# Layer 0's exponentials read the score bank head by head, and all steps stand in a new order

**Profile.** One profiled execution on the slowest core, in us unless ns is written; L12 is line 12 of the kernel. 1 busy time (PEld: TensorE's weight loads), 2 busy tenths in 40 slices (PEclk: granted clock), 3 DMA queues, 4 the chain that ended last, 5 costly groups with the idle time before them and its releaser, 6 DMA issues.

```text
span 201.2 us, 5251 instructions; the slowest of 8 cores (199.5 to 201.2 us)
## 1 busy us (share of the span) xinstructions
PE 189.1 (94%) x1840; PEld 159.7 (79%) x1840; DVE 164.2 (82%) x581; ACT 144.2 (72%) x401; POOL 80.7 (40%) x110
## 2 busy tenths in 40 slices
PE   7858999999999989899998999999999999999991
PEld 6747887899679987667685967877675999999990
DVE  1459999898999679989999889898892598769863
ACT  3366776856797505899769899969999477756752
POOL 3069313592252341620001200743313756958740
PEclk9999999999999999999999999999999999999999
DMA  5898000899914942004000000170405900391000
GB/s 109 176 226 184 2 5 3 95 153 270 203 23 110 192 136 105 0 0 119 3 2 0 3 0 0 28 249 3 156 7 123 297 0 0 54 325 48 3 28 26
DMA packets 11258, 17.43 MB, mean 87 GB/s; under 512 B 1632, under 2 KB 8416, under 8 KB 11232
## 3 DMA queue, kind: packets, MB, share of 16 engines
q1 hardware_dynamic: 11232, 17.10, 35.6%
HBM read 16.27 MB, written 0.82 MB: 85 GB/s over the span
## 4 chain that ended last, share of the span: by engine, by line
PE 66%; DVE 13%; ACT 8%; DMA 4%; POOL 4%; issue 2%; SPq 1%; DVEq 0%; ACTq 0%; POOLq 0%
PE shared L742 6%; PE shared L608 5%; ACT e L1011 5%; PE outs L727 4%; PE shared L610 4%; PE shared L609 4%; PE scores L799 4%; DMA ident_x<-in_ident_x 4%; PE turned L709 4%; PE turned L815 3%; PE outs L834 3%; DVE e L1155 3%; PE scores L685 2%; PE shared L767 2%; DVE e L1167 2%; PE turned L897 2%
## 5 line engine op out<-in xcount | busy, mean ns | idle before, releaser
L1011 ACT ACTIVATE e<-e,neg_max 128x256 f32<-128x256 f32 x64 | 31.6, 505 | 0.0
L974 ACT ACTIVATE pT<-turned 128x512 f32<-128x512 f32 (+1 forms) x48 | 25.9, 592 | 3.5 <-PE turned L815 3.2
L1386 POOL TENSOR_TENSOR h_lo<-pT,h_hi 128x256 fp32r<-128x256 f32 x31 | 22.4, 740 | 7.9 <-ACT h_hi L1056 7.7
L1155 DVE CUSTOM_DVE_ANT_0 e<-scores,bias 128x256 f32<-128x256 f32 x64 | 23.3, 419 | 2.4 <-PE scores L799 2.3
L608 PE MATMUL shared<-xT_hi,w_hi 128*128 128x256 f32 x64 | 20.0, 312 | 2.2 <-ACT kT L957 1.7
L1167 DVE TENSOR_SCALAR e<-e,inv_sum 128x256 f32<-128x256 f32 x64 | 19.9, 353 | 1.1
L799 PE MATMUL scores<-kT,qT 64*128 64x256 f32 x128 | 18.1, 401 | 0.9 <-DVE neg_max L1155 0.9
L1361 POOL TENSOR_TENSOR experts_lo<-raw,experts_hi 128x384 fp32r<-128x384 f32 x9 | 8.8, 1010 | 24.4 <-ACT experts_hi L943 24.4
L609 PE MATMUL shared<-xT_lo,w_hi 128*128 128x256 f32 x64 | 18.0, 282 | 0.0
L610 PE MATMUL shared<-xT_hi,w_lo 128*128 128x256 f32 x64 | 18.0, 281 | 0.0
L1356 POOL TENSOR_TENSOR e<-e,inv_sum 128x320 f32<-128x320 f32 x16 | 11.1, 722 | 16.2 <-DVE inv_sum L1144 16.2
(11 more groups left out here) (219 smaller groups left out, 567.8 us busy)
## 6 DMA issues: line engine op xcount, KB each, us to landing
bias<-line_scratch SPq DMA_DIRECT2D x16, 192.0 KB, 6.2
raw<-in_w_qkv SPq DMA_DIRECT2D x10, 256.0 KB, 7.4
v<-comb_scratch SPq DMA_DIRECT2D x4, 512.0 KB, 6.8
qT<-comb_scratch SPq DMA_DIRECT2D x4, 512.0 KB, 10.1
raw<-in_experts SPq DMA_DIRECT2D x3, 576.0 KB, 3.7
raw<-in_experts SPq DMA_DIRECT2D x2, 768.0 KB, 4.3
w_out<-in_w_out SPq DMA_DIRECT2D x2, 512.0 KB, 4.7
raw<-in_w_qkv SPq DMA_DIRECT2D x4, 128.0 KB, 4.8
```

Source lines behind the costliest of these rows:

```text
L974: act.activation(pT[0:rows, b, part], turned[0:rows, part], ACT.Copy).then_inc(ready.sem, 1)
L1011: ins = act.activation(part, part, ACT.Exp, bias=neg_max[:, b, c:c + 1], scale=-1.0, accum_out=prob_sum[:, b, c:c + 1])
L1155: dve.tensor_tensor_reduce(e[:, b, c * SEQ:(c + 1) * SEQ], scores[:, par, qt * SEQ:(qt + 1) * SEQ], bias[:, half * HALF + 2 * pair + par, ...
L1386: pool.tensor_tensor(h_lo[:, g % RING, :], h[:, g % 3 * SEQ:(g % 3 + 1) * SEQ], h_hi[:, g % RING, :].bitcast(F32), ALU.subtract).then_inc( ...
```

**Starting point.**

| what | value |
|---|---|
| time, median of 3 runs | 204.77 us (204.21 to 204.87) |
| span of the profiled execution, slowest core | 201.2 us (cores 199.5 to 201.2) |
| TensorE matmul busy | 189.1 us, 94% of the span |
| VectorE busy | 164.2 us, 82% |
| ScalarE busy | 144.2 us, 72% |
| GpSimd busy | 80.7 us, 40% |
| granted TensorE clock, mean of a core | 0.996 to 1.000 |
| chain that ended last | PE 66%, DVE 13%, ACT 8%, DMA 4%, POOL 4% |

**Reference program.**

```python
q, k, v = (fold(q), fold(k), fold(v))          # (B, nw, HEADS=16, SEG=64, 64)
k = jnp.concatenate([pmk, k], axis=3)          # 16 memory keys ahead
v = jnp.concatenate([pmv, v], axis=3)
sim = jnp.einsum('bwhid,bwhjd->bwhij', q, k) * scale
sim = jnp.where(mask, sim, -jnp.inf)           # causal in the window
attn = jax.nn.softmax(sim, axis=-1)
out = jnp.einsum('bwhij,bwhjd->bwhid', attn, v)
...
x = _layernorm(x + _L0_attn_ref(x, ...), axis=-1)   # attention, layer 0
x = _layernorm(x + _L0_ffn_ref(x, ...), axis=-1)    # blockwise FP4 products
x = _layernorm(x + _L1_attn_ref(x, ...), axis=-1)   # attention with a bias
x = _layernorm(x + _L1_ffn_ref(x, ...), axis=-1)    # 16 experts and a shared one
```

**Patch.** VectorE no longer writes the shifted scores to SBUF: a score step there is the maximum alone. ScalarE reads each head's 80 columns from the score bank itself, with that head's negated maximum as the bias of the exponential, four instructions in place of one. TensorE's next scores wait for those exponentials and not for the subtraction. All steps have new places in the table, those of layer 1 too; 21 of its lines are shown, the others are changed in the same way.

```diff
@@ -149,61 +149,61 @@
 TIMETABLE = {
-    "rms": (0, 7),
-    "scale": (1, 13),
-    "mem": (11, 34),
-    "turn0": (4, 21),
-    "w0": (2, 3, 5, 6, 8, 17, 18, 22),
-    "qk0": (12, 14, 15, 16, 29, 30, 31, 32, 43, 44, 45, 46, 55, 62, 66, 78),
-    "v0": (19, 36, 67, 69, 100, 101, 104, 128),
-    "S0": (20, 27, 41, 51, 61, 70, 102, 108),
-    "E0": (23, 33, 47, 50, 80, 83, 105, 122),
-    "D0": (26, 39, 58, 59, 74, 75, 106, 127),
-    "T0": (38, 49, 63, 68, 85, 91, 123, 132),
-    "V0": (52, 54, 71, 72, 129, 130, 131, 152),
-    "O0": (53, 60, 79, 81, 124, 125, 126, 154),
-    "P0": (76, 77, 148, 157),
-    "norm_attn0": (86, 90, 161, 162),
-    "wq": (28, 35, 37, 40, 42, 48, 56, 64, 65, 73),
-    "warm": (9, 10, 24, 25, 82, 89, 109, 110, 115, 133, 158, 159, 168, 169, 206, 207),
-    "norm_ffn0": (156, 242),
-    "line": (57,),
-    "w1": (118, 149, 150, 181, 182, 204),
-    "turn1": (160, 247),
...
+        "rms": (0, 8),
+        "scale": (3, 11),
+        "mem": (14, 18),
+        "turn0": (4, 20),
+        "w0": (1, 2, 5, 6, 7, 15, 17, 26),
+        "qk0": (9, 10, 12, 13, 23, 27, 29, 31, 32, 39, 43, 46, 61, 62, 68, 77),
+        "v0": (16, 35, 49, 66, 98, 101, 123, 135),
+        "S0": (19, 25, 38, 45, 55, 75, 82, 105),
+        "E0": (21, 30, 37, 48, 63, 78, 99, 111),
+        "D0": (24, 41, 42, 52, 72, 79, 107, 121),
+        "T0": (44, 50, 56, 65, 90, 97, 120, 138),
+        "V0": (53, 71, 73, 76, 103, 116, 137, 147),
+        "O0": (59, 67, 70, 74, 113, 130, 131, 155),
+        "P0": (80, 81, 144, 154),
+        "norm_attn0": (83, 85, 146, 161),
+        "wq": (28, 33, 36, 40, 47, 51, 57, 58, 60, 64),
+        "warm": (34, 100, 102, 128, 136, 151, 153, 156, 157, 159, 160, 181, 183, 186, 209, 326),
+        "norm_ffn0": (152, 238),
+        "line": (22,),
+        "w1": (54, 69, 149, 171, 188, 234),
+        "turn1": (158, 246),
...
 }
@@ -397,8 +397,8 @@
             if step[0] == "y":
                 engine.wait_ge(*final.after(("norm_ffn1", step[1])))
 
-        scores0_full, row_max = marks("scores0_full", ("S0",), 2), marks("row_max", ("S0",), 2)
-        shifted0, exp0_ready = marks("shifted0", ("S0",), 2), marks("exp0_ready", ("E0",), 2)
+        scores0_full, row_max0 = marks("scores0_full", ("S0",), 2), marks("row_max0", ("S0",), 2)
+        exp0_ready = marks("exp0_ready", ("E0",), 2)
         sums0, inverse0, probs0 = (marks(x, ("D0",), 2) for x in ("sums0", "inverse0", "probs0"))
         turned0_full, pT0_ready = marks("turned0_full", ("T0",), 2), marks("pT0_ready", ("T0",), 2)
         outs0_full, o0_ready = marks("outs0_full", ("V0",)), marks("o0_ready", ("O0",))
@@ -502,7 +502,7 @@
         def last_of(steps, b):
             return [x for x in steps if shifted1.number[("S1", *x[1:])] % BUFFERS == b][-1]
 
-        last_s0, last_v0, last_t0 = shifted0.steps[-1], o0_ready.steps[-1], pT0_ready.steps[-1]
+        last_s0, last_v0, last_t0 = row_max0.steps[-1], o0_ready.steps[-1], pT0_ready.steps[-1]
         last_s1, last_v1, last_t1 = shifted1.steps[-1], o1_ready.steps[-1], pT1_ready.steps[-1]
         block = ctx.enter_context(nc.Block())
 
@@ -664,14 +664,14 @@
                     s, a = t // QT, t % QT
                     for pair in range(PAIRS - 2, PAIRS):
                         wait_emptied(pe, ("qk0", s, half, pair))
-                    if shifted0.number[step] == 0:
+                    if row_max0.number[step] == 0:
                         pe.wait_ge(mask_loaded, 32)
                     if t == 0:
                         pe.wait_ge(*mem_k_placed.after(("mem", half)))
                     for par in range(2):
 
-                        if (older := shifted0.before(step)):
-                            pe.wait_ge(*shifted0.after(older, par + 1))
+                        if (older := row_max0.before(step)):
+                            pe.wait_ge(*exp0_ready.after(("E0", *older[1:]), par + 1))
                         r = slice(par * WIN, (par + 1) * WIN)
                         for w in range(2):
                             pe.matmul(scores[w * WIN:(w + 1) * WIN, par, 0:4 * KEYS0], ident16[r, r], mask[r, :], start=True,
@@ -699,7 +699,7 @@
                     for _ in range(2):
                         pe.matmul(outs[:, to, 0:P], ident[:, :], ident[:, :], start=True, stop=True)
                 elif kind == "T0":
-                    b = shifted0.number[("S0", *at)] % BUFFERS
+                    b = row_max0.number[("S0", *at)] % BUFFERS
                     for par in range(2):
                         pe.wait_ge(*probs0.after(("D0", *at), par + 1))
 
@@ -790,7 +790,7 @@
                     if (older := shifted1.before(step)):
                         pe.wait_ge(*shifted1.after(older))
                     else:
-                        pe.wait_ge(*shifted0.after(last_s0))
+                        pe.wait_ge(*exp0_ready.after(("E0", *last_s0[1:])))
 
                     for qt in range(QT):
                         q0, k0 = s * SEQ + qt * P, s * SEQ_KEYS0
@@ -959,15 +959,18 @@
                     t, half = at
                     act.activation(v0[0:WIN, t % 2, half, 0, :], bank[0:WIN, :], ACT.Copy).then_inc(read.sem, 1)
                 elif kind == "E0":
-                    b = shifted0.number[("S0", *at)] % BUFFERS
+                    b = row_max0.number[("S0", *at)] % BUFFERS
                     for par in range(2):
-                        act.wait_ge(*shifted0.after(("S0", *at), par + 1))
-                        part = e[:, b, par * 4 * KEYS0:(par + 1) * 4 * KEYS0]
-                        act.activation(part, part, ACT.Exp).then_inc(exp0_ready.sem, 1)
+                        act.wait_ge(*row_max0.after(("S0", *at), par + 1))
+                        for n in range(4):
+                            c = par * 4 + n
+                            ins = act.activation(e[:, b, c * KEYS0:(c + 1) * KEYS0],
+                                                 scores[:, par, n * KEYS0:(n + 1) * KEYS0], ACT.Exp, bias=neg_max[:, b, c:c + 1])
+                        ins.then_inc(exp0_ready.sem, 1)
                 elif kind == "T0" or kind == "T1":
                     full, ready, first, rows = ((turned0_full, pT0_ready, "S0", KEYS0) if kind == "T0" else
                                                 (turned1_full, pT1_ready, "S1", P))
-                    b = (shifted0 if kind == "T0" else shifted1).number[(first, *at)] % BUFFERS
+                    b = (row_max0 if kind == "T0" else shifted1).number[(first, *at)] % BUFFERS
                     for par in range(2):
                         part = columns(par)
                         act.wait_ge(*full.after(step, par + 1))
@@ -1123,18 +1126,14 @@
                     t, half = at
                     dve.tensor_copy(v1[:, t, half, :], bank).then_inc(read.sem, 1)
                 elif kind == "S0":
-                    b = shifted0.number[step] % BUFFERS
+                    b = row_max0.number[step] % BUFFERS
                     for par in range(2):
                         sc = scores[:, par, 0:4 * KEYS0].rearrange("p (h k) -> p h k", k=KEYS0)
                         nm = neg_max[:, b, par * 4:(par + 1) * 4]
                         dve.wait_ge(*scores0_full.after(step, par + 1))
-                        dve.tensor_reduce(nm, sc, AX, ALU.max, negate=True).then_inc(row_max.sem, 1)
-                        dve.wait_ge(*row_max.after(step, par + 1))
-                        to = e[:, b, par * 4 * KEYS0:(par + 1) * 4 * KEYS0].rearrange("p (h k) -> p h k", k=KEYS0)
-                        dve.tensor_tensor(to, sc, nm.unsqueeze(2).broadcast_to([P, 4, KEYS0]), ALU.add)\
-                           .then_inc(shifted0.sem, 1)
+                        dve.tensor_reduce(nm, sc, AX, ALU.max, negate=True).then_inc(row_max0.sem, 1)
                 elif kind == "D0":
-                    b = shifted0.number[("S0", *at)] % BUFFERS
+                    b = row_max0.number[("S0", *at)] % BUFFERS
                     for par in range(2):
                         four = slice(par * 4, (par + 1) * 4)
                         dve.wait_ge(*exp0_ready.after(("E0", *at), par + 1))
```

More of the change, by code:

```diff
@@ L151 @@
 TIMETABLE = {
-    "rms": (0, 7),
-    "scale": (1, 13),
-    "mem": (11, 34),
[16 rows of a table removed]
[L171 to L176, removed]
-    "warm": (9, 10, 24, 25, 82, 89, 109, 110, 115, 133, 158, 159, 168, 169, 206, 207),
-    "norm_ffn0": (156, 242),
-    "line": (57,),
[13 rows of a table removed]
[L193 to L198, removed]
[8 rows of a table removed]
+        "rms": (0, 8),
+        "scale": (3, 11),
+        "mem": (14, 18),
[16 rows of a table added]
+        "gate": (106, 108, 185, 190),
+        "upper": (109, 110, 191, 192),
+        "qh": (112, 115, 118, 122, 125, 127, 132, 134, 139, 140, 114, 117, 119, 124, 126, 129, 133, 141, 142, 143,
+         193, 197, 199, 202, 204, 206, 208, 211, 214, 216, 196, 198, 201, 203, 205, 207, 210, 217, 219, 225),
+        "hT": (145, 148, 227, 232),
+        "down": (150, 236),
```

(9 more changed lines are left out.)

**Effect.** New time over old: 1.0337, so slower.

| | before | after |
|---|---|---|
| time, median | 204.82 us (204.21 to 205.11, 4 runs) | 211.70 us (210.43 to 212.55, 4 runs) |
| ratio | | 1.0337 (95% interval 1.0283 to 1.0391) |
| spans of the eight cores, profiled execution | 199.5 to 201.2 us | 202.6 to 210.6 us |
| granted TensorE clock, mean of a core | 0.996 to 1.000 | 0.967 to 0.988 |

The kernel became slower by 3.4%. Some executions run in a slower state, with a low clock on the cores of one die; every ratio here goes by the others. Two things stand out ahead of any reading: no core is at full clock any more, and the cores, which do the same work, now differ by 8.0 us.

A forecast was written before the change was run, and what follows sets the result against it. The prediction took TensorE to bound the kernel: 0.5 us score wait gone, about 0.5 us of other waits lessened, less 0.2 us for ScalarE's longer queue, gives 0.8 us gained, to 204.0 us, range 201.6 to 206.9.

The forecast's parts named there:

- TensorE bounds the kernel where the change acts: Around layer 0's scores: TensorE busy all 10.00 us of 40 to 50 us; only 0.5 us waiting put down to VectorE's subtraction.
- VectorE loses 7.9 us and the small exponentials add 8.2 us to ScalarE: Layer 0's scores: sixteen 0.49 us subtractions go; each 466 ns exponential becomes four of 244 ns, 0.51 us more, sixteen times.
- the score bank is held longer, and the new order can cover it: Layer 0's scores: bank held about 2.4 us against 1.9; projection work between the first score steps can cover it.
- about 0.5 us of the waits of 1.7 and 1.2 us goes: TensorE's waits at the projection and for `pT`: lessened about 0.5 us by earlier weights, quantisation and layer 1 on VectorE.
- the warming matmuls are as many as before and cost the same: TensorE's warming matmuls: same number and same cost as before, so no term for them in the forecast time.
- the strongest way to the other side: From 15 to 55 us: exponentials nearer 350 ns, ScalarE gains 15 us, TensorE waits 2 us more, 206.8 us; slower given 0.32.

**Why the prediction was wrong.**

**The main cause.** TensorE's own instructions come late. They are fetched over the same DMA engines as the data, in blocks of 16 KB, about 123 matmuls each. The new order lets the bulk transfers of layer 1 begin at 20.9 instead of 34.9 us; the block that TensorE needs at its 334th matmul, and on some cores the one at the 457th, then comes late among them, and TensorE stops for 2.0 to 3.6 us in sum on each core, with nothing in the profile that ends the stop. On the slowest core the granted clock was 0.66 of full speed over the 10 us after the second stop, 3.4 us more by estimate. A kernel in the new order that holds those transfers by one wait, and has two weight steps of layer 1 later, took 1.0186 times the time of before; its control, equal but for that wait, took 1.0440. That wait alone is worth 2.5%, 5.2 us, there. Against the changed kernel itself, at 1.0337, the two edits together gave back 1.5%, 3.1 of its 6.9 us. About 2 us more came back when the start was mended as well, and 1.8 us are left.

Point by point:

- That TensorE bounds the kernel where the change acts, and only 0.5 us of its waiting is put down to the subtraction. This was right. The gain to be had from the exchange was small, and that wait did go.
- That VectorE loses 7.9 us and the small exponentials add 8.2 us to ScalarE. The subtractions, 7.9 us, are gone, though VectorE's busy time as a whole fell by 5.9 us only. ScalarE's busy time in exponentials rose from 6.8 to 14.9 us, by 8.1. That the sum fits is partly luck: one instruction takes 359 ns from start to end and not the 244 that the prediction reckoned with, but they overlap, and eight take 1.86 us where 1.96 were reckoned. The mean length of a group and what it occupies of the engine are two numbers; the second is busy time over count.
- That the score bank is held longer, and the new order can cover it. This was right, and was more than a detail: with the new exponentials in the old order TensorE waited seven times for them, 4.6 us on the slowest core, and the kernel took 1.0527 times the time of before. Old code in the new order took 1.0364, the whole change 1.0337.
- That about 0.5 us of the waits of 1.7 and 1.2 us goes, because weights, quantisation and layer 1 come earlier. This is the step that failed, in two ways. First, it looked at what an earlier step takes off VectorE's queue and not at what it sets going on the DMA queues. The step "line", a small product for layer 1's bias, went from place 57 to 22; behind its store in SyncE's order stand 1.5 MB of weights and, right after them, 1.5 MB of bias. The profile of before had the fact in it: DMA was empty from 20 to 35 us, in which two blocks of TensorE's code moved unhindered. Second, the weights that come earlier now stand ahead of the scaling of the input on VectorE. The wait of 1.7 us did go and that of 1.2 us stayed, but on the slowest core TensorE waits 1.7 us for the scaled input instead, and 0.8 to 2.2 us on every core, where before none did. The term was 0.5 us gained. In its place the transfers cost 5.2 us by the control, of which 3.1 us came back against the changed kernel itself, and the wait for the input comes on top.
- That the warming matmuls are as many as before and cost the same. The number was right, the conclusion wrong. None stands before the first projections any more, and the granted clock there was 0.51 of full speed from 10 to 12.5 us on the slowest core. The Trainium skill, page "TensorE: Matmul & The Clock Gate", section "Part 1: The HAM clock gate", names two states, 1.2 and 2.4 GHz; the trace agrees, with 0.50 and 1.00 in the undivided stretches. With two warming steps in front and "line" late again, on top of the held transfers, the time fell from 1.0186 to 1.0088, some 2 us. Either part without the held transfers gave nothing back: 1.0358 with the warming steps in front, 1.0455 with "line" late.
- That the strongest way to the other side is small exponentials nearer 350 ns and 2 us more waiting of TensorE, 206.8 us. The direction held and the reason did not; the range ended at 206.9 us, and 211.7 were measured.

What stays open: 0.9%, 1.8 us, is left when the transfers are held and the start is mended. The wait for the scaled input is still there, 2.0 to 2.3 us on the three slowest cores, whose spans are 203.1 to 203.5 us against 202.1 to 202.6 on the others; so it is a likely part of what is left, but no run put the scaling back ahead of the weights. Nor is it settled by a timed run how much the exchange itself brings in the new order.

**What to carry to other kernels.**

When an order is changed, follow every step that moves to what it releases on the DMA queues, and ask what else travels there; in a kernel whose code is long, the instructions do. Ask also what now stands behind it on its own engine. Here the stops with no releaser that stood at the same matmul on every core that had them, in the middle of a row of like instructions, were late code; they went when the transfers were held, with the order of TensorE untouched. Where a bulk transfer does least harm was tried in one place only, behind the blocks it had held up. A quiet stretch of the DMA row is not a free place for loads until the code that crosses in it has been counted. And as long as such a stop sat behind them, the other improvements at the start showed nothing.

**What the runs showed of the hardware.**

- A block of 16 KB, which mostly moves within 0.9 to 1.4 us once it is on its way, came over 5 us late behind one store of 511 KB: in one program, the core whose store was issued at 34.6 us got its blocks in time and had no such stop, and the core whose store was issued at 35.8 us stopped for 3.3 us. The issue time alone doesn't sort the cores: one at 35.2 us stopped, one at 35.5 us didn't.
- Cores with the same program and data of the same shape differed by 9.1 us in span, 203.0 to 212.1. About 8 us of that were one stop of 4.6 us for late code and, by estimate, 3.4 us at a granted clock of 0.66 over the 10 us around its end.
- Small ScalarE instructions from PSUM with a bias overlap: 128 x 80 exponentials of 359 ns each follow one another every 0.23 us.
